# Attention and feed-forward in one block, with waits where all engines met, and the first tile of x made in four pieces

### What is the reference?

```python
x = x + attention(layernorm(x), ctx, ctx, Wq, bq, Wk, bk, Wv, bv, Wo, bo)   # rotary, causal, 16 heads
x = x + ffn(layernorm(x), w_gate, w_up, w_down)

def act_qdq(x):                       # one scale from the peak of the WHOLE tensor
    scale = jnp.maximum(jnp.max(jnp.abs(x)) / 32767.0, 1e-12)
    return jnp.clip(jnp.round(x / scale), -32768.0, 32767.0) * scale

def ffn(x, w_gate, w_up, w_down):
    x = act_qdq(x)
    up = act_qdq(x @ lpbq_dequant(w_up).T)      # weights: 4 bits, blocks of 32
    gate = act_qdq(x @ lpbq_dequant(w_gate).T)
    sig = fixed_qdq_u16(jax.nn.sigmoid(gate))
    gate = act_qdq(gate * sig)
    o = act_qdq(gate * up)
    return o @ lpbq_dequant(w_down).T
```

### What was edited?

The two stages no longer open a block each. Each returns five functions, one for an engine, and one block calls the attention's function and then the feed-forward's on every engine. PSUM is one tensor for both stages, and the small tables of the feed-forward get addresses of their own ahead of attention's buffers. In place of the meeting, TensorE waits until the last bank of attention has been read, and ScalarE waits for attention's stores after its two high halves; SyncE still waits for the stores before its first load. Tile 0 of x is made in four pieces of one chunk each, and the first bank's product waits for each piece's low half in turn. The rest of the diff moves counts to the new numbers of signals and changes indentation.

```diff
-        with nc.Block() as block:
-            @block.sync
-            def _(sp):
+    early.stored = [(s, 16 * B * ST // 2) for s in (*s_x1out, *s_xn2out)]
+    early.banks_read = s_evac, max(at.value[key] for key in at.value if key[0] is s_evac)
+
+    def sync(sp):
...
-def three_pass_product(pe, bank, chunks, left, right):
+def three_pass_product(pe, bank, chunks, left, right, ready=None):
     n = 0
     for c in range(chunks):
+        if ready is not None:
+            pe.wait_ge(ready, c + 1)
...
+    def tiles_done(t):
+        return t + C
...
-                high(0)
+        for c in range(C):
+            act.wait_ge(s_int, c + 1)
+            act.activation(xp[0][:, 0, c], xi[0][:, c], ACT.Copy).then_inc(s_hi, 1)
                 high(1)
+        for s, value in early.stored:
+            act.wait_ge(s, value)
...
-                integers(0)
+        dve.wait_ge(s_xn[0], 16)
+        for c in range(C):
+            dve.tensor_scalar(xi[0][:, c].rearrange("p (s n) -> p s n", s=ST), xn[0][:, :, c * P:(c + 1) * P],
+                              sc.col(X_INV), None, ALU.mult).then_inc(s_int, 1)
+        for c in range(C):
+            dve.wait_ge(s_hi, c + 1)
+            dve.tensor_tensor(xp[0][:, 1, c], xi[0][:, c], xp[0][:, 0, c], ALU.subtract).then_inc(s_lo, 1)
                 integers(1)
-                integers_low(0)
                 integers_low(1)
...
-            @block.tensor
-            def _(pe):
+    def tensor(pe):
+        pe.wait_ge(*early.banks_read)
                 pe.wait_ge(s_ready, X_READY)
...
-                    if ic == 0:
-                        pe.wait_ge(s_lo, t + 1)
-                    projection(r, w, ic, t % 2)
+            if ic == 0 and t > 0:
+                pe.wait_ge(s_lo, tiles_done(t))
+            projection(r, w, ic, t % 2, first=r == 0)
...
+        with nc.Block() as block:
+            @block.sync
+            def _(sp):
+                first[0](sp)
+                then[0](sp)
...
+            @block.tensor
+            def _(pe):
+                first[4](pe)
+                then[4](pe)
```

More of the change, by code:

```diff
@@ L1771, in block_program, with _ @@
         peak_x, ident = sb("peak_x", [P, ST], F32), sb("ident", [P, P], F32)
-        early = attention_stage(nc, x, ctxT, attn_w, [b_qkv[0], b_qkv[1], b_qkv[2], b_o], rope, x1, xn2T, peak_x, ident,
-                                wf, ctx)
-        ffn_stage(nc, wf, xn2T, x_int, g_raw, u_raw, w_down, x1, out, peak_x, ident, early)
+        table = sb("f_scalars", [P, N_SCALARS], F32)
+        peak_g, peak_f, peak_u, peak_o = (sb(f"f_peak_{n}", [P, N], F32) for n in "gfuo")
+        ones, xtop, spare = sb("f_ones", [1, P], F32), sb("f_xtop", [1, 1], F32), sb("f_spare", [P, 1], F32)
+        tables = table, peak_g, peak_f, peak_u, peak_o, ones, xtop, spare
+        bank = ctx.enter_context(nc.psum_tensor("bank", [P, 8, 512], F32))
+        early, first = attention_stage(nc, x, ctxT, attn_w, [b_qkv[0], b_qkv[1], b_qkv[2], b_o], rope, x1, xn2T, peak_x,
+                                       ident, wf, bank, ctx)
+        then = ffn_stage(nc, wf, xn2T, x_int, g_raw, u_raw, w_down, x1, out, peak_x, ident, early, tables, bank, ctx)
+        with nc.Block() as block:
[3 more added lines that the diff above has]
+                then[0](sp)
+            @block.gpsimd
+            def _(pool):
+                first[1](pool)
+                then[1](pool)
+            @block.scalar
+            def _(act):
+                first[2](act)
+                then[2](act)
+            @block.vector
+            def _(dve):
+                first[3](dve)
+                then[3](dve)
+            @block.tensor
+            def _(pe):
+                first[4](pe)
+                then[4](pe)
 def rope_tables():
```

2285 lines of the change are left out of this document (1132 added, 1153 removed).

### Where does the old version spend its time?

How to read it: one execution, slowest core, us unless ns; L and a number is a source line. 1 busy time by engine, 2 the same in 40 slices (tenths; PEclk the granted TensorE clock), 3 DMA queues, 4 the chain that set the end, 5 groups by cost and what they waited for, 6 DMA issues and landing times.

```text
span 1639.4 us, 23437 instructions
## 1 busy us (share of the span) xinstructions
PE 1465.0 (89%) x8595; PEld 681.2 (42%) x8595; DVE 1229.0 (75%) x2214; ACT 999.7 (61%) x1326; POOL 347.9 (21%) x601
## 2 busy tenths in 40 slices
PE   3899999999999999987999999999999303999997
PEld 1344444444444444433544444444444101444443
DVE  5788989899899889995765654699998988354441
ACT  5677868676767676653333332799969987243340
POOL 3252545454544544451000000000000000000000
PEclk9999999999999999997999999999999756999999
DMA  5222223232323212335445443688733778244532
GB/s 211 73 84 102 69 76 123 82 113 89 117 82 119 80 61 77 116 130 205 167 180 187 174 186 122 244 295 290 287 142 122 283 279 348 90 168 154 183 139 96
DMA packets 96627, 251.71 MB, mean 154 GB/s; under 512 B 13440, under 2 KB 38400, under 8 KB 93056
## 3 DMA queue, kind: packets, MB, share of 16 engines
q1 hardware_dynamic: 95552, 249.42, 42.3%
q10 hardware_dynamic: 960, 0.79, 0.1%
HBM read 139.79 MB, written 84.93 MB: 137 GB/s over the span
## 4 chain that ended last, share of the span: by engine, by line
PE 37%; issue 8%; ACT 6%; DVE 1%; DMA 1%; SPq 0%; POOLq 0%; POOL 0%; ACTq 0%; DVEq 0%
PE f_bank L1097 21%; PE f_bank L1727 15%; ACT f_gq L1376 3%; ACT f_stage L1357 1%; ACT f_size L1383 1%; PE f_bank L1692 1%; DMA f_res<-scratch_x 1%; ACT f_sig L1369 0%; DVE f_res L1663 0%; DVE f_gq L1588 0%; DVE f_xp L1508 0%; DVE f_xi L1502 0%; DVE f_oi L1646 0%; ACT f_xp L1344 0%; DVE f_peak_u L1525 0%
## 5 line engine op out<-in xcount | busy, mean ns | idle before, releaser
L1727 PE MATMUL f_bank<-f_w_up_down,f_op 128*128 128x512 f16 x1152 | 251.2, 381 | 95.0 <-DVE f_op L1656 95.0
L821 DVE CUSTOM_DVE_ANT_0 a_sc<-a_sc,a_causal 128x512 f32<-128x512 f32 (+3 forms) x512 | 238.8, 512 | 35.3 <-PE a_sc L952 34.1
L1097 PE MATMUL f_bank<-f_xp,f_w_gate 128*128 128x512 f16 x1152 | 254.2, 382 | 7.5 <-DVE f_xp L1508 7.5
L1097 PE MATMUL f_bank<-f_xp,f_w_up_down 128*128 128x512 f16 x1152 | 249.5, 379 | 2.7 <-ACT f_stage L1357 2.7
L1357 ACT ACTIVATE f_stage<-f_bank 128x512 f32<-128x512 f32 x192 | 108.0, 593 | 198.9 <-PE f_bank L1097 185.5
L735 ACT ACTIVATE a_pt<-a_sct 128x512 f32<-128x512 f32 x320 | 178.8, 593 | 67.8 <-PE a_sct L974 65.1
L1727 PEld LDWEIGHTS f_bank<-f_w_up_down,f_op 128*128 128x128 f16 x1152 | 113.2, 98 | 233.0 <-issue 98.7
L629 POOL TENSOR_SCALAR_AFFINE_SELECT a_pt<-a_pt 128x256 f32<-128x256 f32 (+1 forms) x320 | 137.0, 446 | 171.7 <-ACT a_pt L735 171.2
L1097 PEld LDWEIGHTS f_bank<-f_xp,f_w_gate 128*128 128x128 f16 x1152 | 113.2, 98 | 141.9 <-issue 8.9
L1097 PEld LDWEIGHTS f_bank<-f_xp,f_w_up_down 128*128 128x128 f16 x1152 | 112.4, 98 | 139.7 <-ACT f_stage L1357 3.1
L1331 POOL PARTITION_ALL_REDUCE f_scalars<-f_scalars x4 | 1.4, 351 | 610.0 <-DVE f_scalars L1484 610.0
(11 more groups left out here) (172 smaller groups left out, 2381.9 us busy)
## 6 DMA issues: line engine op xcount, KB each, us to landing
f_u<-scratch_u_raw SPq DMA_DIRECT2D x62, 768.0 KB, 6.0
scratch_g_raw<-f_stage SPq DMA_DIRECT2D x32, 768.0 KB, 3.3
f_raw<-scratch_g_raw SPq DMA_DIRECT2D x32, 768.0 KB, 4.7
scratch_u_raw<-f_stage SPq DMA_DIRECT2D x32, 768.0 KB, 3.7
a_ks<-a_qkp SPq DMA_DIRECT2D x186, 64.0 KB, 2.1
a_qs<-a_qkp SPq DMA_DIRECT2D x186, 64.0 KB, 2.1
f_wraw<-in_wf SPq DMA_DIRECT2D x36, 256.0 KB, 4.6
a_ct<-in_ctxT SPq DMA_DIRECT2D x8, 1024.0 KB, 9.2
```

Source lines behind the costliest of these rows:

```text
L821: last = dve.tensor_tensor_reduce(bank[:, col:col + w], bank[:, col:col + w], causal[:, S - w:], 1.0, LOWEST, ALU.add, ALU.max, accum_out= ...
L1097: last = pe.matmul(bank, left(a, c), right(z, c), start=n == 0, stop=n == 3 * chunks - 1)
L1727: last = pe.matmul(bank[:, (i * ST + st) % 8].rearrange("p (r n) -> p r n", r=C), op[:, c, a, j, cols], w_down[:, rows_of, z, ic % C, :], ...
```

### How long did it take before?

| | before |
|---|---|
| median of 3 runs | 1641.16 us (1639.28 to 1641.92) |
| the profiled execution | 1641.12 us |
| its span | 1639.4 us |
| mean granted TensorE clock | 0.956 |
| TensorE matmul busy | 1465.0 us, 89% |
| VectorE busy | 1229.0 us, 75% |
| ScalarE busy | 999.7 us, 61% |
| GpSimd busy | 347.9 us, 21% |

### What was expected?

The prediction saw a serial hand-over, with TensorE nearly idle until the first gate matmul, as the bound. Savings of 3.15 + 2.5 = 5.65 us took 1641.2 to 1635.6 us, range 1632.5 to 1638.8.

### What happened to the run time?

Run time stayed within half a per cent, down by 0.39%.

| | before | after |
|---|---|---|
| median of 5 runs each | 1641.16 us (1639.28 to 1643.92) | 1634.23 us (1632.98 to 1635.55) |
| ratio after to before | | 0.9961, 95% interval 0.995 to 0.9972 |
| the profiled execution: span | 1639.4 us | 1633.8 us |
| mean granted TensorE clock | 0.956 | 0.958 |
| TensorE matmul busy | 1465.0 us | 1465.1 us |

The kernel became faster, by 6.9 us between the medians and, by the interval, 4.6 to 8.2 us. The spans of the two profiled executions lie 5.6 us apart: that of before took 1641.12 us, its median, that of after 1635.55 us, the longest of its five. TensorE does the same amount of work; what went away is time in which it stood idle.

What follows compares the result with a forecast made beforehand.

Steps and rivals of the forecast that it cites:

- The hand-over: Between attention and feed-forward: TensorE's transpose of the peak needs only attention's last bank read, moving 756.90 to about 753.75, 3.15 us less.
- The four pieces: Feed-forward's tile 0 in quarters: first gate matmul about 2.1 us after the integers start instead of 4.64, 2.5 us less.
- TensorE hides the other pieces: First gate bank: TensorE's three matmuls a piece, 1.3 us at half clock, cover making tile 0's remaining pieces.
- The clock ramp costs the same, begun earlier: Gate's start: TensorE begins at half clock with the same ramp, only earlier; no gain or cost, 60 matmuls staying 15.72 us.
- The way to a slower kernel that was named: Gate's start: half clock through most of 60 matmuls, not about 13; 10.2 us more, 1645.8 us; chance of slower 0.04.
- Tile 1 comes in time: Feed-forward's second tile: low half ready about 7.8 us after the integers start, about 2 us before the third bank needs it.
- Everything behind moves up whole: After the first gate matmul: all later work hangs on TensorE and shifts earlier unchanged; weight loads land in time.
- Moved buffers could have disturbed attention: Attention: moved buffers that disturb it could eat part of the gain; no size given.

Runs made afterwards that it cites:

- waits alone: Changed kernel with tile 0 whole again, in one block, moved buffers and single PSUM tensor kept: 1636.77 us, ratio 0.9979 to the kernel before.
- meeting put back: Changed kernel with its two stages in two blocks again, so all engines meet between them; pieces, buffers and waits kept: 1637.56 us, ratio 0.9984 to before.
- the second comparison: Unaltered changed kernel measured once more on one chip beside the kernel before (1640.33 us): 1633.38 us, ratio 0.9966.
- stores first: Changed kernel, one block, no meeting, but TensorE also waits for all of attention's stores before turning the peak: 1636.69 us, ratio 0.9983 to before.

### Why was the prediction right?

The kernel became 6.9 us faster between the medians (1641.16 to 1634.23 us, interval 4.6 to 8.2 us). The main cause: on the only path from attention to the feed-forward, TensorE's first gate matmul comes 5.62 us sooner after attention's last PSUM bank was read, 4.15 us instead of 9.77. Of that, 3.14 us were a wait for stores that nothing on this path needs and the meeting behind it, and 2.48 us were three whole-tile instructions in a row that now overlap in quarters.

- *The hand-over, forecast at 3.15 us less.* The transpose of the peak now follows the last bank's read by 0.05 us, before by 3.19: 3.14 us. With the waits alone and tile 0 whole, the kernel took 1636.77 us against 1640.33 beside it, 3.4 us less by the ratio.
- *What it was made of*, which the forecast left open. In one block, but with TensorE waiting for attention's stores, the transpose came 2.67 us after the last read, and the kernel took 1636.69 us where the changed kernel took 1633.38. So about 2.6 us of the gain are the wait for the last store, issued at the very end of attention, and 0.5 to 0.6 us come with the meeting: 0.3 us are its own, and 0.2 to 0.3 are VectorE's reduction of the peak, which had to run behind it and in one block is done earlier.
- *The four pieces, forecast at 2.5 us less.* From the start of the integers to the first matmul: 4.64 before, 2.16 after, 2.48 us. With the two blocks and their meeting put back and the pieces kept, the kernel took 1637.56 us, 2.6 us less than before by the ratio. The quarters were sized well: four integer pieces took 1.68 us (1.6 forecast), a first low piece 0.34 (0.37).
- *TensorE hides the other pieces.* At the lower clock its three matmuls for a piece take 1.3 us, a piece of VectorE about 0.4; its weight loads stay 0.42 us apart through the first bank.
- *The clock ramp costs the same, begun earlier.* The first 60 gate matmuls took 15.72 us before and 15.74 after. That the two agree to 0.02 us is luck: in six executions of five kernels they took 15.09 to 16.03 us, so the runs show an equal ramp only to within some 0.9 us. The way to a slower kernel that was named, most of them at half clock for some 10 us more, didn't occur in any of them.
- *Tile 1 comes in time.* Its low half was ready 7.57 us after the start of the integers (7.8 forecast), and the third bank, which needs it, began 2.4 us later (765.81), where about 2 us were forecast.
- *Everything behind moves up whole.* From the first gate matmul to the end it was 875.92 us before and 875.79 after. SyncE's first weight load came no earlier (756.64 and 756.72 us), and in a second execution of the changed kernel it came at 758.06, and the gate didn't wait for it.
- *Moved buffers could have disturbed attention.* With the changed kernel's buffers, but the two blocks and their meeting put back, the kernel was 1.1 to 4.1 us faster than before, where the pieces account for 2.39 us in the trace. By that interval the buffers cost at most 1.3 us; a smaller effect of either sign stays open.

The two savings add up: by the traces 3.14 with the waits alone and 2.39 with the pieces alone make 5.5, and together they gave 5.62. The forecast of 1635.6 us was 1.4 us above the measured median. This difference is not explained. The traces show 5.6 us, the two comparisons of medians 6.9 and 6.95, the ratio of the second comparison 5.6, and both intervals hold all of these. Both profiled executions of the changed kernel took longer than their median (1635.55 against 1634.23 us, 1635.0 against 1633.38), so what made the others shorter stands in no trace. The landing of the last store varies (below) and lay on the path before, so it may have cost more in other executions than in the profiled one; no run here shows that.

### What carries over to other kernels?

At a seam between two stages, list for each engine what the next stage's first instruction reads, and wait for that alone: here the first thing needed was one PSUM bank, and the meeting waited for a store issued only then. Where a serial run of instructions on different engines stands ahead of an idle TensorE, cut the first tile, and only the first, along the dimension in which the products consume it; the rest of its length hides behind the first products. The gain is worth its full length only if the next bound (second tile, weight loads) has slack, so work out when each is needed before counting on it.

### What did the runs show of the hardware?

- The all-engine meeting between two blocks was cheap: 0.5 to 0.6 us (3.19 and 3.28 us with it, 2.67 with only the store wait in its place), of which 0.21 and 0.30 us are a reduction on VectorE that it held back.
- The wait for the last 256 KB store varied from run to run: from its issue to SyncE's next DMA it was 2.49 us with stores first (751.91 to 754.40), 2.48 with waits alone (752.54 to 755.02), 2.84 in the changed kernel (753.88 to 756.72) and 3.96 in its second execution (754.10 to 758.06). What lengthened the last two is not shown.
- Attention's last read of a bank came between 751.89 and 754.08 us in five executions whose attention code is the same, 2.2 us apart. Two spans alone couldn't have told the two parts of this change; the steps counted from that read agree within 0.01 us, and the one with the meeting in it within 0.09 (3.19 and 3.28).
- The first 60 gate matmuls took between 15.09 us (meeting put back) and 16.03 us (stores first), depending on when the clock went from 1.2 to 2.4 GHz: from 760 to 765 us it was 0.76 in the changed kernel's second execution (15.17 us) and 0.54 with stores first (16.03 us), though both began the gate within 0.43 us of each other (758.23 and 758.65).
